# Attention's batch loops on five engines, written out as straight code

## The edit

The five loops over batches (SyncE, TensorE, ScalarE and VectorE over batches 1 to 7, GpSimd over batches 1 to 6) become Python loops: the same body is written out once for each batch, with constants where a register stood, in awaited semaphore values and in addresses. Two small things follow. In batch 7 SyncE no longer loads q and k of batch 0 once more at its end (8 transfers that nothing used, which the loop could not leave out), and the final wait counts them no longer. GpSimd's conditions on the tile's number are now decided by that number itself; no operation changes by it.

```diff
@@ def wait_past(eng, sem, value)
-            if not isinstance(value, int) or value > 0:
+            if value > 0:
                 eng.wait_ge(sem, value)
@@ def sp_turns(sp, b, mode)
                     nb, nq = (b, q + 1) if q + 1 < QUADS else (b + 1, 0)
-                    if not isinstance(nb, int) and nq == 0:
-                        nb = nb % BATCH
-                    wait_past(sp, s_done[1], STEPS * b + QT * q)
-                    sp.sem_inc(held, 1)
-                    load_qk(sp, nb, nq)
+                    if nb < BATCH:
+                        wait_past(sp, s_done[1], STEPS * b + QT * q)
+                        sp.sem_inc(held, 1)
+                        load_qk(sp, nb, nq)
@@ def pool_tiles(pool, b, final)
-                early = n if isinstance(b, int) else TILES
-                if early >= QT:
+                if n >= QT:
...
@@ sync
-                with sp.Fori(1, BATCH) as b:
+                for b in range(1, BATCH):
                     sp_turns(sp, b, "steady")
...
-                sp.wait_ge(qk_in[0], DMA * LOADS_QK * (BATCH * QUADS // 2 + 1))
+                sp.wait_ge(qk_in[0], DMA * LOADS_QK * BATCH * QUADS // 2)
@@ tensor
-                with pe.Fori(1, BATCH) as b:
+                for b in range(1, BATCH):
                     pe_turns(pe, b, "steady")
@@ scalar
-                with act.Fori(1, BATCH) as b:
+                for b in range(1, BATCH):
                     act_turns(act, b, "steady")
@@ vector
-                with dve.Fori(1, BATCH) as b:
+                for b in range(1, BATCH):
                     dve_turns(dve, b, "steady")
@@ gpsimd
-                with pool.Fori(1, BATCH - 1) as b:
+                for b in range(1, BATCH - 1):
                     pool_tiles(pool, b, False)
```

More of the change, by code:

```diff
@@ L1023, in pool_tiles @@
                     pool_norm(pool, n + 1, 0, 0, STEPS * (b + 1) + QT * (HEADS - 1))
-                if early >= 1:
+                if n >= 1:
                     pool_choose(pool, n - 1, (k - 1) % 2)
-                if early >= 2:
+                if n >= 2:
                     pool_scatter(pool, n - 2, k - 2)
-                if early >= 1:
+                if n >= 1:
                     pool_hit_pos(pool, n - 1)
```

## The program it belongs to

```python
q, k = rope(x @ wq.T), rope(x @ wk.T)            # 8 sub-heads of 64
v = x @ wv.T                                      # 4 heads of 128
probs = softmax(einsum('bhtd,bhsd->bhts', q, k) / SCALING)
diff = probs[:, :, 0] - lam * probs[:, :, 1]
attn = rms_norm(einsum('bhts,bhsd->bhtd', diff, v)) * subln_weight
x = layernorm(x + attn @ wout.T)
gate_vals, idx = top_k(softmax(x @ gate_w.T), 6)
y = sum over the chosen experts of gate * (silu(xe @ w1) * (xe @ w3)) @ w2
x = layernorm(x + y + shared_network(x))
```

## The kernel as it stood

| | |
|---|---|
| time, median of 3 runs | 3492.09 us (3491.49 to 3496.78) |
| the profiled execution's own time | 3494.64 us |
| its span in the profile | 3492.9 us |
| mean granted TensorE clock | 0.976 |
| TensorE matmul busy | 3248.4 us, 93% |
| VectorE busy | 2492.3 us, 71% |
| ScalarE busy | 1947.4 us, 56% |
| GpSimd busy | 1332.6 us, 38% |
| HBM traffic | 183 GB/s over the span |

### Profiler output for the unedited kernel

How to read it: one execution, slowest core, us unless ns; L and a number is a source line. 1 busy time by engine, 2 the same in 40 slices (tenths; PEclk the granted TensorE clock), 3 DMA queues, 4 the chain that set the end, 5 groups by cost and what they waited for, 6 DMA issues and landing times. The chain is left out here.

```text
span 3492.9 us, 57614 instructions
## 1 busy us (share of the span) xinstructions
PE 3248.4 (93%) x17410; PEld 2585.4 (74%) x17410; DVE 2492.3 (71%) x3686; ACT 1947.4 (56%) x3427; POOL 1332.6 (38%) x2153
## 2 busy tenths in 40 slices
PE   8999995899999999999999997859999999999998
PEld 7888883577677777777777775648888888888876
DVE  6777775789999898989999896425555555555544
ACT  2222223777778787878788785314444444444434
POOL 0000000026666666666666666642222222222222
PEclk9999996999999999999999998979999999999999
DMA  6666665446565665656566565236677777777775
GB/s 249 224 224 228 223 225 170 122 129 172 148 174 157 163 164 155 172 153 175 156 164 165 155 171 170 89 99 193 200 210 214 204 216 217 211 209 212 214 247 205
DMA packets 339104, 641.55 MB, mean 184 GB/s; under 512 B 39008, under 2 KB 137888, under 8 KB 335024
## 3 DMA queue, kind: packets, MB, share of 16 engines
q1 hardware_dynamic: 301152, 574.51, 53.6%
q0 software_dynamic: 34112, 47.45, 7.5%
q10 hardware_dynamic: 3600, 16.78, 1.2%
HBM read 422.90 MB, written 215.94 MB: 183 GB/s over the span
## 5 line engine op out<-in xcount | busy, mean ns | idle before, releaser
L986 DVE TENSOR_REDUCE att_neg_max<-att_ps_s 128x1 f32<-128x1024 f32 x512 | 599.6, 1212 | 51.9 <-PE att_ps_s L759 51.8
L875 ACT ACTIVATE sh_plain_room<-att_ps_s,att_neg_max 128x1024 f32<-128x1024 f32 x512 | 569.9, 1115 | 112.9 <-DVE att_neg_max L986 90.6
L759 PE MATMUL att_ps_s<-sh_room 64*128 64x512 f32 x3072 | 439.3, 418 | 73.3 <-ACT sh_plain_room L875 38.1
L1074 POOL DMA_INDIRECT slots<-att_entry,att_slot x384 | 390.9, 1018 | 155.0 <-issue 99.9
L759 PEld LDWEIGHTS att_ps_s<-sh_room 64*128 64x128 f32 x3072 | 291.2, 190 | 179.8 <-issue 143.6
L921 DVE SCALAR_TENSOR_TENSOR sh_plain_room<-sh_plain_room,att_weight 128x1024 f32<-128x1024 f32 x256 | 337.3, 1318 | 0.0
L86 PE MATMUL exp_ps_ab<-sh_room 128*128 128x512 f32 x792 | 324.3, 409 | 12.5 <-DVE exp_z L220 6.6
L715 PE MATMUL att_ps_t<-att_ident,sh_plain_room 128*128 128x128 f32 x2048 | 297.8, 280 | 27.3 <-ACT sh_room L813 17.8
L1597 POOL DMA_INDIRECT total<-exp_ye,exp_rows x64 | 108.3, 1693 | 554.7 <-ACT exp_ye L1466 425.6
L88 PE MATMUL exp_ps_ab<-sh_room 128*128 128x512 f32 x792 | 312.4, 394 | 0.0
L87 PE MATMUL exp_ps_ab<-sh_room 128*128 128x512 f32 x792 | 312.1, 394 | 0.0
(11 more groups left out here) (281 smaller groups left out, 8148.2 us busy)
## 6 DMA issues: line engine op xcount, KB each, us to landing
sh_plain_room<-in_w_t SPq DMA_DIRECT2D x64, 1408.0 KB, 6.3
sh_room<-k_parts SPq DMA_DIRECT2D x260, 256.0 KB
sh_room<-v_parts SPq DMA_DIRECT2D x64, 1024.0 KB
sh_room<-q_parts SPq DMA_DIRECT2D x260, 128.0 KB
v_parts<-proj_v_out SPq DMA_DIRECT2D x64, 512.0 KB, 3.3
x_parts<-att_x_t SPq DMA_DIRECT2D x64, 512.0 KB, 2.9
sh_plain_room<-in_w_t SPq DMA_DIRECT2D x64, 512.0 KB, 4.2
sh_room<-x_parts SPq DMA_DIRECT2D x15, 2048.0 KB, 12.7
```

Source lines behind the costliest of these rows:

```text
L759: last = nc.tensor.matmul(ps_s[s][:, cols], q_buf[q % 2][rows, q_part, q_cols], k_buf[q % 2][rows, k_part, cols], start=m == 0, stop=m == 2)
L875: nc.scalar.activation(prob[s][i][:], ps_s[s][:], ACT.Exp, bias=neg_max[:, s, i : i + 1], accum_out=total).then_inc(exp_done[s], 1)
L986: nc.vector.tensor_reduce(neg_max[:, s, i : i + 1], ps_s[s][:], AX.X, ALU.max, negate=True).then_inc(max_done[s], 1)
L1074: nc.gpsimd.indirect_dma_start(slots, bass.IndirectOffsetOnAxis(ap=slot[four][:, c : c + 1], axis=0), entry[four][:, c, :], None, bounds_c ...
```

## A guess before measuring

TensorE was taken to bound attention, busy 192.5 of 200 us. Terms: 3492.1 - 11.1 - 0.9 = 3480.1 us, forecast as 3481; no range as such, but 3486 with half the gain and 3495 to 3500 us if the change backfired.

## Timing with the edit

New time over old: 1.0072, so slower.

The straight kernel takes 3517.84 us (median of 6 runs, 3514.74 to 3522.74), the kernel before 3491.91 us (3491.49 to 3499.25). The ratio is 1.0072 (95% interval 1.0060 to 1.0084): slower by 0.7%, where 0.3% faster was forecast. All of it is in attention: its first and last score products start at 561.3 and 2152.9 us, against 561.5 and 2126.9 us before, 26 us later at the end.

The account below looks back on a forecast made before the run.

Parts of the forecast that it names:

- The turn gaps: Attention, where the batch loop turns: six idle gaps vanish in straight code; TensorE's 11.1 us pass to the end nearly whole.
- The rival that part of the gaps only hid other waits: Attention's six gaps partly hid TensorE's waits for ScalarE and VectorE; half the gain would leave 3486 us; no chance given.
- The register arithmetic for waits and addresses: Inside the loop body: it goes too, but TensorE's gaps there are small, so nothing counted beyond about 1 us.
- The strongest other side: Attention's batches: seven body copies fetch worse or denser TensorE gets less clock; one per cent costs 13.5 us, 3495 to 3500.

## Review

### Why the prediction was wrong

**Main cause.** GpSimd's program became 0.1 us slower at one place, and that lost a race with VectorE in every router tile. In straight code a semaphore wait that the loop did beside GpSimd's slot conversion comes behind it, and the first of six scattered stores starts 0.96 instead of 0.87 us after the conversion. The second then starts 0.08 us after VectorE's combine of the two probabilities, which reads two SBUF tiles, instead of together with it, and takes 2.02 instead of 0.98 us. GpSimd is about 1.1 us late then, and its next long operation, a product, falls on the tile's third combine, which takes 2.24 instead of 1.26 us. GpSimd's operations for the layer norm go on when that combine ends, 1.0 us later than before, and TensorE, which sets the pace, waits 0.97 us for the normed tile in 48 of 48 tiles (46.4 us from 800 to 2000 us). Shown from both sides: with that one wait moved ahead of the conversion, all loops still straight, the kernel took 3473.5 us instead of 3517.8 us; with two waits that were already satisfied put there in the looped kernel, it took 3531.3 us instead of 3490.7 us. These runs show where the loss starts; the way by the third combine is read from the timelines, and no run took it apart.

**The turn gaps go, and their time reaches the end.** Right, and too small. The forecast took 11.1 us from TensorE's six idle times before the scores, and 0.9 us more. With SyncE, TensorE, ScalarE and VectorE straight and GpSimd's loop kept, the kernel took 3474.4 us against 3490.7 us: 16 us. Eight tiles take 195.2 us with a turn and 192.9 us without, 14 us for six turns; a turn costs 2.3 us, not the 1.8 us of the idle time at the head of the first matmul: the router tile that holds it takes 26.2 us where 23.8 stood. The rival that part of the gaps only hid other waits, so that half of the gain would be left, falls with this.

**The register arithmetic for waits and addresses goes, and nothing is counted for it beyond about 1 us.** This is the step that failed. It was judged by TensorE's gaps alone. On GpSimd it was worth 44 us the other way, as the moved wait shows. On GpSimd the register operation carried a wait along for free, beside a running conversion; taken away, it left a semaphore instruction more on GpSimd's own chain. GpSimd was 38% busy, which says nothing here: at that point its chain has a deadline, and it was met by less than 0.1 us.

**GpSimd's loop was taken as one of five.** The forecast summed the gaps of TensorE and VectorE and never looked at GpSimd. With GpSimd's loop alone written out the kernel took 3522.2 us; the change of its loop is a loss of about 32 us in one setting (3522.2 against 3490.7) and 43 us in the other (3517.8 against 3474.4), larger than the gain of the four others together. The trace of before already held the answer: in batch 0, which is straight code, three of four router tiles took 24.7 to 24.9 us and the second scatter 2.0 us; from GpSimd's entry into its loop to the loop's end, three of four took 23.8 us, turns apart, and the scatter 0.97 us. A part that is already written in the new form is a sample of the kernel after, and it was not read.

**The strongest other side: seven copies are fetched worse, or the clock falls.** Neither. It gave 3495 to 3500 us, where 3517.8 us were measured: it had the sign, but neither the size nor the reason. The granted clock is 1.00 in the windows of the kernel after, and with all five engines in straight code and one wait moved the kernel took 3473.5 us, less than with loops.

**The meeting on SBUF and the turn.** In the tile read above, the second scatter began 0.08 us behind a combine and ended 0.83 us after the combine's end, and the fourth combine took 1.95 us where a GpSimd operation of 1.04 us had begun 0.17 us before it, but 1.27 us in the run that cut that operation to 0.20 us. A VectorE instruction that has two SBUF inputs and a GpSimd instruction that reads SBUF contend for a shared port pair, which is an exclusive lock: "Issue order, not op shape, decides who blocks" (the Trainium skill, SBUF — State Buffer, Who interferes with whom). The traces agree that one of the two stays whole and the other waits, and for these two meetings also on the order. For the third combine the recorded starts do not bear it out: the combine began 0.12 us before the product and was stretched to 2.24 us, while the product kept its 1.04 us. GpSimd's records are rough, and what the order of issue was there no row shows.

TensorE sat idle 1.8 to 2.0 us at each of its six turns, and the straight version of its program shows no such wait. A taken branch out of the fetched window costs a fetch before the engine goes on (the Trainium skill, Runtime: NRT & Kernel Launch, Instruction fetch mechanics). The trace of before is in line with that, but no row of it tells that the idle time is a fetch.

What is left open: over all tiles read, a scatter that began up to 0.05 us behind a combine was not held, and one that began 0.08 us behind was; this bounds the point of no return but doesn't explain it. How much of the 1.0 us would be left if the scatter were late and the third combine kept its 1.26 us was not measured. And GpSimd's spans are rough, their ends above all.

### What to carry to other kernels

Writing out a loop changes more than its turns: waits and register operations fall at other places in every engine's program, and on an engine with many short dependent steps that shifts starts by 0.1 us. Where GpSimd and VectorE meet in a fixed pattern on two-input SBUF operations, look at which of the two starts first and by how much; a margin of 0.1 us that repeats in 48 tiles is worth some 43 us here, and moving one wait ahead of the instruction before it buys it back. If a kernel already has a part in the form that the change would give it, compare that part's period with the loop's before any sum.

### What the runs showed of the hardware

- Two rhythms of one program: with the one wait moved a router tile took 23.8 us in three of four tiles and 25.0 to 25.2 us in the fourth; with the wait where it was, 24.7 us and 26.1 to 26.2 us. Which of them a tile gets goes by whether its second scattered store starts at most 0.05 us behind a VectorE combine or at least 0.08 us behind it (304 tiles of seven traces). A slow tile did not make the next one slow: between 960 and 2060 us the run with the wait moved had two of them alone, each followed by a fast one.
- A store's issue on GpSimd that came behind the combine ended 0.84 to 0.86 us after the combine's end, whether it began 0.08 or 0.45 us behind it. Its own duration rose from 0.98 to 2.02 us in the tile shown, while the five others in the tile kept 0.97 to 1.11 us.
- In all 170 tiles with a late scatter the third combine, which met GpSimd's product, ended 1.09 us after the product's end, whether it had begun up to 0.18 us ahead of the product or up to 0.19 us behind it.
- Semaphore instructions on GpSimd are not free even when satisfied: two more, of 17 ns each in the raw records, moved the first scatter by 0.19 us (gap 0.86 to 1.05 us).
- A loop's turn on this core cost 2.3 us, in bodies of 32 steps on four engines that wait for each other.
